# A four-pass graph network on one core: rows' parts loaded straight into the buffer that float32r products read, and counts placed by bf16 products

**Trace summary.** How to read it: one execution, slowest core, us unless ns; L and a number is a source line. 1 busy time by engine, 2 the same in 40 slices (tenths; PEclk the granted TensorE clock), 3 DMA queues, 4 the chain that set the end, 5 groups by cost and what they waited for, 6 DMA issues and landing times.

```text
span 3204.3 us, 46357 instructions
## 1 busy us (share of the span) xinstructions
PE 2389.2 (75%) x15792; PEld 1749.8 (55%) x15792; DVE 1331.5 (42%) x3395; ACT 1286.3 (40%) x2083; POOL 2227.5 (70%) x2323
## 2 busy tenths in 40 slices
PE   3666666756666679978888877778898677788975
PEld 2444444444444467756666655556576555566653
DVE  6666666666665356611313132122131312322414
ACT  0333333333332245544455534445455343354530
POOL 7777777777777700177777775777777767777774
PEclk9888878788887789988999988999999888898997
DMA  4455554454555459877878877779787777787964
GB/s 134 161 172 170 172 172 155 152 173 154 174 172 170 153 187 343 297 262 255 305 271 295 298 251 244 242 253 320 261 309 274 239 243 248 249 286 251 313 195 129
DMA packets 338457, 729.62 MB, mean 228 GB/s; under 512 B 45859, under 2 KB 181497, under 8 KB 329243
## 3 DMA queue, kind: packets, MB, share of 16 engines
q0 software_dynamic: 111216, 318.91, 31.5%
q10 hardware_dynamic: 124112, 231.65, 20.5%
q1 hardware_dynamic: 102875, 175.86, 15.4%
HBM read 592.65 MB, written 133.57 MB: 227 GB/s over the span
## 4 chain that ended last, share of the span: by engine, by line
PE 54%; issue 15%; DVE 13%; DMA 8%; ACT 4%; DVEq 3%; ACTq 1%; POOL 0%; SPq 0%
PE ps L1044 22%; PE ps L914 8%; PE ps L896 6%; PE ps L952 5%; PE ps L1031 4%; DMA hbuf<-parts_d 4%; PE ps L962 4%; DVE vreg L1228 3%; DVE vreg L1216 2%; PE ps L926 2%; PE ps L918 2%; DMA xs<-x_d 1%; DVEq L1222 1%; DMA ad_d<-vreg 1%; PE ps L939 1%
## 5 line engine op out<-in xcount | busy, mean ns | idle before, releaser
L606 POOL DMA_INDIRECT ring<-table_d,idx x1416 | 1357.6, 959 | 500.1 <-issue 429.5
L606 POOL DMA_INDIRECT ring<-in_x_dram,idx x832 | 854.2, 1027 | 260.4 <-issue 251.5
L1044 PE MATMUL ps<-wide,taken 128*128 128x512 f32 x3528 | 954.9, 421 | 19.4 <-issue 14.2
L1044 PEld LDWEIGHTS ps<-wide,taken 128*128 128x128 f32 x3528 | 679.3, 201 | 239.3 <-issue 86.4
L769 ACT CAST wide<-abuf 128x1024 fp32r<-128x1024 bf16 x441 | 461.6, 1047 | 528.3 <-PE ps L1044 459.8
L896 PE MATMUL ps<-ring,hot 128*32 128x256 f32 x4496 | 357.1, 441 | 393.4 <-issue 357.1
L1189 DVE TENSOR_TENSOR acc<-acc,ps 128x256 f32 x281 | 116.5, 415 | 988.5 <-PE ps L914 987.3
L896 PEld LDWEIGHTS ps<-ring,hot 128*32 128x32 f32 x4496 | 141.0, 120 | 535.7 <-issue 468.7
L914 PE MATMUL ps<-place,strips 128*128 128x128 f32 x2248 | 356.6, 309 | 88.9 <-ACT strips L650 61.9
L914 PEld LDWEIGHTS ps<-place,strips 128*128 128x128 f32 x2248 | 331.5, 220 | 138.6 <-ACT strips L650 90.2
L726 ACT CAST vreg<-ps 128x600 bf16<-128x600 f32 x360 | 224.8, 664 | 333.9 <-PE ps L926 198.2
(11 more groups left out here) (128 smaller groups left out, 1769.6 us busy)
## 6 DMA issues: line engine op xcount, KB each, us to landing
abuf<-ad_d ACTq DMA_DIRECT2D x63, 1792.0 KB, 9.6
hbuf<-parts_d ACTq DMA_DIRECT2D x63, 1024.0 KB
hbuf<-parts_d ACTq DMA_DIRECT2D x63, 768.0 KB
ad_d<-vreg SPq DMA_DIRECT2D x24, 1568.0 KB, 6.5
parts_d<-vreg SPq DMA_DIRECT2D x72, 512.0 KB, 5.5
h_d<-ureg SPq DMA_DIRECT2D x23, 1024.0 KB
ureg<-h_d POOLq DMA_DIRECT2D x23, 1024.0 KB, 8.2
ring<-table_d,idx POOLq DMA_INDIRECT x1416
```

Source lines behind the costliest of these rows:

```text
L606: pool.indirect_dma_start(out=ring[:, i % SLOTS, j, :], out_offset=None, in_=table[0:N, :], in_offset=at).then_inc(g["rows"][i % SLOTS], 16)
L1044: ins = pe.matmul(ps[:, 2 + 4 * q + h, 0:(n1 - 4 * q) * P].rearrange("p (s n) -> p s n", n=P), taken[:, k % 2, e * D + h * P:e * D + (h + ...
```

**Old kernel.**

| | before |
|---|---|
| time, median of 3 | 3199.7 us |
| profiled execution, its own time | 3206.19 us |
| span of the profile | 3204.3 us |
| PE busy | 2389.2 us (75%) |
| POOL busy | 2227.5 us (70%) |
| DVE busy | 1331.5 us (42%) |
| ACT busy | 1286.3 us (40%) |
| mean granted TensorE clock | 0.885 |

**Computes.**

```python
def _L0_gnn_ref(x, edge_index, W1, b1, gamma, beta, W2, b2):
    src, dst = (edge_index[0], edge_index[1])
    agg = jax.ops.segment_sum(x[src], dst, num_segments=x.shape[0])
    h1 = (agg + x) @ W1 + b1                       # 256 -> 1024
    mean = jnp.mean(h1, axis=0)
    var = jnp.mean(jnp.square(h1 - mean), axis=0)
    h1 = jax.nn.relu((h1 - mean) * jax.lax.rsqrt(var + BN_EPS) * gamma + beta)
    return jax.nn.relu(h1 @ W2 + b2)               # 1024 -> 256

def _L1_gnn_ref(x, edge_index, W1, b1, W2, b2, W3, b3):
    # src, dst: the edges and one more loop for each node
    deg = jax.ops.segment_sum(jnp.ones_like(dst, jnp.float32), dst, num_segments=n)
    dinv = jnp.where(deg > 0, jax.lax.rsqrt(deg), 0.0)
    norm = dinv[src] * dinv[dst]
    def layer(h, W, b):
        msg = (h @ W.T)[src] * norm[:, None]
        return jax.nn.relu(jax.ops.segment_sum(msg, dst, num_segments=n) + b)
    return layer(layer(layer(x, W1, b1), W2, b2), W3, b3)

x = _layernorm(x + _L0_gnn_ref(x, edge_index, ...))
x = _layernorm(x + _L1_gnn_ref(x, edge_index, ...))
```

**Change tried.** ScalarE's second copy in each dense step (`taken` from `hbuf`) is gone: `hbuf` itself is declared float32r, is loaded through a float32 view, and is read by the matmuls. A part of `hbuf` is therefore reloaded when the steps that read it are done, and TensorE, not ScalarE, waits for the load. The first two adjacency blocks are widened inside the loop of the dense network. In pass 0 the counts of edges and a copy of `place`, made by ScalarE, are bf16 for the product that places the counts.

```diff
-        counts = sb("counts", [P, 2, HALVES])
+        counts = sb("counts", [P, 2, HALVES], BF16)
+        placeb = sb("placeb", [P, 2, HALVES, WIN], BF16)
...
-        hbuf = sb("hbuf", [P, BLOCKS, HALVED * D])
+        hbuf = sb("hbuf", [P, BLOCKS, HALVED * D], F32R)
         wide = sb("wide", [P, 2, NSG, P], F32R)
-        taken = sb("taken", [P, 2, HALVED * D], F32R)
...
             def keep_strips(a, i):
                 g = aggs[a]
+                wait(act, g["sum"], i - 1)
+                if a == 0:
+                    act.wait_ge(g["hot"], i + 1)
+                    act.copy(placeb[:, i % 2, :, :], place[:, i % 2, :, :])
                 act.wait_ge(g["strip"], i + 1)
-                wait(act, g["sum"], i - 1)
                 ins = act.copy(strips[:, i % 2, :], ps[:, 4, :])
...
             def load_rows(n, e, stored_by):
-                wait(act, s_wide, (n - 1) * BLOCKS + l1)
+                wait(act, s_step, (n - 1) * BLOCKS + l1)
...
-                act.dma_start(hbuf[:, l0:l1, :], parts[...
+                act.dma_start(hbuf[:, l0:l1, :].bitcast(F32), parts[...
...
             def widen(k):
                 n, bl = k // BLOCKS, k % BLOCKS
                 if bl == 0:
                     act.wait_ge(s_ld[n % 2], (n // 2 + 1) * 16)
-                if bl in (0, FRONT):
-                    act.wait_ge(s_rl[bl // FRONT], (n + 1) * 16)
                 wait(act, s_step, k - 1)
-                act.copy(wide[:, k % 2, :, :], abuf[n % 2][:, :, bl * P:(bl + 1) * P])
-                act.copy(taken[:, k % 2, :], hbuf[:, bl, :]).then_inc(s_wide, 1)
+                act.copy(wide[:, k % 2, :, :], abuf[n % 2][:, :, bl * P:(bl + 1) * P]).then_inc(s_wide, 1)
...
             def feed(k, stored_by):
-                k += 2
                 n, bl = k // BLOCKS, k % BLOCKS
-                if k < 3 * STEP:
-                    widen(k)
-                    if bl in (FRONT - 1, BLOCKS - 1) and n + 1 < 3 * ND * DLOADS:
-                        load_rows(n + 1, bl // FRONT, stored_by)
+                if k + 2 < 3 * STEP:
+                    widen(k + 2)
+                if bl in (FRONT - 1, BLOCKS - 1) and n + 1 < 3 * ND * DLOADS:
+                    load_rows(n + 1, bl // FRONT, stored_by)
...
+                if r == MLOAD + 4:
+                    widen(0)
+                    widen(1)
             roots(0, mlps, NCH, CHUNK)
             act.wait_ge(mlps["relu"], NCH + 1)
-            for k in range(2):
-                widen(k)
             load_block(1)
...
-                        ahead = ((k + 2) // BLOCKS + 1) // (ND * DLOADS) + 1 > a
+                        ahead = (k // BLOCKS + 1) // (ND * DLOADS) + 1 > a
...
             # TensorE, group_sums of pass 0
-                                        place[:, i % 2, u, :], start=(u == 0), stop=(u == HALVES - 1))
+                                        placeb[:, i % 2, u, :], start=(u == 0), stop=(u == HALVES - 1))
...
             def dense_step(a, d, b):
                 k = step_of(a, d, b)
+                n, bl = k // BLOCKS, k % BLOCKS
+                if bl in (0, FRONT):
+                    pe.wait_ge(s_rl[bl // FRONT], (n + 1) * 16)
                 pe.wait_ge(s_wide, k + 1)
...
-                                            taken[:, k % 2, e * D + h * P:e * D + (h + 1) * P],
+                                            hbuf[:, bl, e * D + h * P:e * D + (h + 1) * P],
```

More of the change, by code:

```diff
@@ L259, in gnn_kernel @@
         KCOLS = DEGC + DH * HID + HT * (NCH + 1) * 6
-        UCOLS = max(KCOLS + 2 * HT * CHUNK, 2 * ACOLS + BCOLS + 2 * NSG * P + 2 * HALVED * D)
+        UCOLS = max(KCOLS + 2 * HT * CHUNK, 2 * ACOLS + BCOLS + 2 * NSG * P)
         u_at[0] = 0
@@ L677, in general @@
                         for e in range(2):
-                            act.wait_ge(s_rl[e], (a * ND * DLOADS + 2) * 16)
+                            act.wait_ge(s_rl[e], (a * ND * DLOADS + 2 - e) * 16)
                 act.wait_ge(gx["go"], a + 1)
@@ L757, in load_rows @@
                     act.wait_ge(s["st"][u], s["stzero"][u] + per * len(range(u, last + 1, 2)))
-                act.dma_start(hbuf[:, l0:l1, :], parts[(a - 1) % 2][(b0 + l0) * P:(b0 + l1) * P, :].rearrange(
+                act.dma_start(hbuf[:, l0:l1, :].bitcast(F32), parts[(a - 1) % 2][(b0 + l0) * P:(b0 + l1) * P, :].rearrange(
                     "(b p) d -> p b d", p=P)).then_inc(s_rl[e], 16)
```

**Outcome.** About level: a run takes 0.22% more time than it did.

| | before | with the change |
|---|---|---|
| time, median | 3201.27 us (17 runs) | 3208.09 us (16 runs) |
| ratio to before | 1 | 1.0022, 95% interval 1.0012 to 1.0031 |
| profiled execution: span | 3204.3 us | 3215.3 us |
| ACT busy | 1286.3 us | 1095.5 us |
| PE busy | 2389.2 us | 2387.6 us |

A forecast was written before the change was run, and what follows sets the result against it. Gathers were taken to bound the kernel wherever the change acts; 0 in the passes, -1 to -3 us in the tails and 0 to +1 for loads gave 3199.7 - 1.5 = 3198 us, range 3192 to 3203.

The forecast's parts named there:

- neither engine paces the gathers: In the passes, 271 us of copies off ScalarE and some TensorE matmul time in pass 0 become waits for rows.
- worth zero in the passes: Time freed on ScalarE and TensorE only becomes waits for gathered rows, so the passes change by 0 us.
- The sum: 0 in the passes, -1 to -3 us in the tails, 0 to +1 for loads: 3199.7 - 1.5 = 3198 us.
- 1,027 ns per gather: Pass 0's gathers were priced at 832 x (1.027 + 0.302) = 1,106 us, idle time behind each included.
- The first two adjacency blocks widened early save nothing: Between passes 0 and 1, early widening saves nothing, since pass 1's gathers wait for the table.
- The feared pile-up of later reloads: Rival: loads pile up over a dense third, GpSimd stops for slots, about 5 us per pass, 3215 us; slower 0.07.
- the one step of margin: Each of 63 hbuf slabs loses one dense step of reload margin, 2.1 us; loads cost 0 to +1 us.
- The tails: Between last gather and stored table, ScalarE's shorter queue saves at most about 1 us at each of three borders.

**Why the prediction was wrong.**

**What the change did.** It made the kernel 0.22% slower (3208.09 us beside 3201.27, ratio 1.0012 to 1.0031), where 3198 us and no change were forecast. (1.6 us of the distance to the forecast is the kernel before itself: 3199.7 us in the first 3 runs, 3201.27 in all 17.) The main cause is the bf16 product that places the counts of edges in pass 0. With that product and its operand's copy alone the kernel was 1.0020 of before (1.0008 to 1.0032); with the product alone, 1.0015 (1.0004 to 1.0027), in a kernel that copies its operand for the first two groups only, so that its counts are wrong but its work is the same; with the copy alone 1.0000 (0.9988 to 1.0012); and the whole change without the bf16 counts was 1.0001 (0.9990 to 1.0012).

**The step that failed: "neither engine paces the gathers", so that less work on TensorE turns into waits for rows, "worth zero in the passes".** The sum had no term for pass 0; it measured about +6 us. It is true that the gathers pace pass 0, and that GpSimd hardly waited for anybody: behind the 7 us for its first indices it waited 1.8 us for TensorE before and 0.6 us with the change. The mistake was to take 1,027 ns per gather as a fixed price. The median gather takes 949 ns in both; the 65 us above that in pass 0 of the kernel before (71 us with the change) are gathers that were stretched, up to 2.3 us, and that goes with what VectorE does at the time. GpSimd's and VectorE's timelines in the kernel with the bf16 product alone, around one such gather:

```profile
572.95 0.95 POOL L607 DMA_INDIRECT ring<-in_x_dram,idx  x1 [0.30 <-issue]
...
574.01 0.41 DVE L1200 TENSOR_TENSOR place<-shift,iota 128x256 f32<-128x256 f32 x1
574.21 1.53 POOL L607 DMA_INDIRECT ring<-in_x_dram,idx  x1 [0.30 <-issue]
574.34 0.70 DVE L1232 TENSOR_TENSOR vreg<-vreg 128x600 bf16 x1
575.25 0.71 DVE L1232 TENSOR_TENSOR vreg<-vreg 128x600 bf16 x1 [0.21 <-DVE vreg L1232]
576.04 0.95 POOL L607 DMA_INDIRECT ring<-in_x_dram,idx  x1 [0.30 <-issue]
```

The gather that meets the end of VectorE's one-hot `place` and two bf16 additions of adjacency tiles takes 1.53 us, its neighbours 0.95 us. A longer one, which meets both of a group's one-hots and an addition, from the kernel before with two added products:

```profile
91.42 2.29 POOL L606 DMA_INDIRECT ring<-in_x_dram,idx  x1 [0.30 <-issue]
91.64 0.41 DVE L1198 TENSOR_TENSOR hot<-rel,iota 128x256 f32<-128x256 f32 x1
91.98 0.42 DVE L1200 TENSOR_TENSOR place<-shift,iota 128x256 f32<-128x256 f32 x1
92.31 0.70 DVE L1232 TENSOR_TENSOR vreg<-vreg 128x600 bf16 x1
```

Counted over pass 0 of the ten traces, with the excess of a gather as its time above the median gather of its trace. "Met" means that a gather of 1.0 us or more overlaps an addition; the last two columns take all gathers that overlap an addition, with and without one of the group's one-hots `hot` and `place` (float32 matrices of zeros and ones that VectorE makes for TensorE's sums):

| counts placed by | kernels | gathers that met an addition | excess of all 832 | of gathers beside an addition and a one-hot | beside an addition, no one-hot |
|---|---|---|---|---|---|
| float32 product | before; copy alone; direct loads alone; change without bf16 counts; before with two added products | 121, 111, 114, 120, 124 | 64.6, 59.3, 58.0, 62.0, 61.2 us | 27.0, 24.1, 25.7, 28.2, 25.4 us | 17.4, 14.7, 15.8, 15.0, 16.6 us |
| bf16 product | counts' part alone; product alone; change with late widening; whole change; counts' part with two added products | 126, 126, 129, 127, 129 | 67.2, 66.1, 64.6, 71.5, 65.5 us | 31.4, 32.2, 24.8, 31.9, 32.6 us | 16.0, 16.0, 18.2, 17.1, 15.8 us |

The mean excess is 61.0 us in the first row and 67.0 us in the second, 6.0 us apart, and 4.5 us of that (26.1 and 30.6 us) lie in gathers that meet an addition and a one-hot together. Gathers that meet an addition and no such one-hot make 0.7 us of it (15.9 and 16.6 us). So what grew is the stretch of gathers that fall on several of VectorE's instructions in a row, not that of bf16 additions by themselves. VectorE waits for the counts' product before it adds a group's window (154 us in pass 0 of the kernel before), and its next one-hots and additions stand behind that in its queue; a product 0.4 us shorter moves them against a stream of gathers 1.25 us apart. That this shift brings them together in the dearer way is argued from the counts in one trace per kernel, whose ranges nearly touch (124 and 126 meetings; 64.6 us of excess on both sides); why this phase is the worse one stays open.

A second difference between executions is as large and must be kept apart. The median gather takes 949 ns in the traces of the kernel before, the whole change and the counts' part alone, and 946 or 947 ns in the other seven; 3 ns on all 2,248 gathers would be 6.7 us (an estimate from these numbers). What sets it is not known. It is not the loss: the kernels with the product alone, with late widening, and with the counts' part and two added products were slower by 0.13 to 0.27% with 946 ns in their traces, and the four kernels with the float32 product that were traced along with them show 946 or 947 ns and no loss.

The Trainium skill (SBUF — State Buffer, "Who interferes with whom") says that VectorE and GpSimd share a pair of ports, so that one blocks while the other holds it, and that a VectorE instruction with two inputs in SBUF contends with a GpSimd instruction that reads SBUF. The trace agrees as far as it can show it: the additions and the one-hots `hot` and `place` have both inputs in SBUF, the gathers read their indices there, and the gathers above took 1.53 and 2.29 us instead of 0.95. Whether VectorE loses time too is not settled: the additions beside stretched gathers take 574 ns in the mean and those beside plain ones 579 in the kernel before, but 587 and 561 ns with the change.

**The clock was not the cause.** With the bf16 product TensorE had about 40 us less to do in pass 0, and its granted clock there fell from 0.83 or 0.84 to 0.79 to 0.81, a different mix of its levels 1.2 and 2.4 GHz. It looked like the reason. Two idle-time products per group with no use brought the clock back to 0.84, and the kernel with bf16 counts still took 1.0027 of before (1.0013 to 1.0041). The same two on the kernel before changed nothing (1.0000).

**"The first two adjacency blocks widened early save nothing": they cost.** The two copies (1.98 us) were put into a loop in which TensorE takes up ScalarE's activations almost as soon as they are done: it waited 1.64 us behind the copies, and 1.92 us in the change without the bf16 counts; with the copies back behind the loop the longest such wait there was 0.28 us. This lies on the path between passes 0 and 1. In the times it is 1.0022 against 1.0013 with the bf16 counts, about 3 us, and 1.0001 against 0.9995 without them, about 2 us; both pairs of intervals overlap, so the traces show the wait, and the times only agree with it.

**What held.** The direct loads alone were 0.9995 of before (0.9986 to 1.0005): 271 us of ScalarE's copies and 42.1 us of its waits for `hbuf` lay beside the path. From the first gather of pass 1 to the end the kernel took 1852.4 us, 1853.8 before. The feared pile-up of later reloads did not come: TensorE's waits for them were at most 4.3 us in all: the one step of margin that the forecast took away was there to give. The tails gained nothing that shows, where 1 to 3 us were forecast. The sum is then: direct loads about -0.05% (at most -0.14), product +0.15 to +0.2%, early copies +0.05 to +0.1%: some +0.2%.

**What to carry to other kernels.**

Where an engine paces a stage with a long stream of equal instructions, compare their mean with their median (1,027 and 949 ns in pass 0 here): the difference can be a price that other engines' timing sets, and a change on an engine ahead of those can move it, also one that only removes work. Compare the medians of the two traces as well, before a difference of their spans is put down to the change. Before moving work to an engine that is "idle", look at the place in its queue, how far ahead of its reader it runs there, and not at its share of the span. And of a change with three parts, the largest need not be the one that shows; here it was a small one, the counts of pass 0.

**What was not expected of the hardware.**

- Work of VectorE goes with longer indirect gathers on GpSimd: 0.95 us becomes 1.0 to 2.3 us. In the kernel before, gathers that overlapped nothing of VectorE's took at most 0.95 us (134 of them), nor did its memsets stretch any (63 gathers, at most 0.95 us). Gathers that overlapped only bf16 additions averaged 1.03 us, only the group's float32 one-hots 1.07 us, and only the tiles' one-hots 1.02 us; those that overlapped all three kinds averaged 1.96 us (20 of them). All 24 gathers of 1.8 us or more overlapped `hot` or `place`, and 21 of them an addition too.
- All stretching together takes 57 to 71 us of GpSimd's time in pass 0, depending on kernel and run, with additions of adjacency tiles beside the stretched gather in 38 to 49 us of it. In the kernel before 92 additions began in the idle 0.3 us between two gathers, and 78 of them touched a stretched gather; of 268 that began inside a gather, 120 began in a stretched one.
- The median gather differs between executions, 946 or 949 ns, in all passes of a trace alike.
- Less work for TensorE lowered its granted clock: with the counts' part alone it was 0.80 over pass 0 instead of 0.84, and the remaining products got longer (128x256 products of the dense network's first layer from 404 to 418 ns). Of 40.5 us saved in the counts' product (71.5 to 31.0), TensorE's busy time between 60 and 1100 us kept 13.1 us (671.28 to 658.20).
